# Layer 0 attention: the transposes of the probabilities get a PSUM bank of their own, and the shared ring shrinks from four banks to three

## The diff under test

T leaves the ring. Its four transposes always write bank 7, under semaphores of their own: t_done when they are done, t_free when VectorE has read them. So a T waits for VectorE's read of the T just before it. All other steps share a ring of three banks (0, 1, 6), so that each waits for the third such step before it, with T no longer counted. The order of steps on every engine, and the instructions that compute, stay as they were. A waits for the same reads of VectorE as before, by the new semaphore.

```diff
--- before.py
+++ after.py
@@ -192,14 +192,14 @@
 
     nc, ps = chip.nc, chip.psum
     C = float(K0) ** -0.5
-
-    NACC = 4
-    acc = lambda n: ps[:, (0, 1, 6, 7)[n % NACC], :]
+    NACC = 3
+    acc = lambda n: ps[:, (0, 1, 6)[n % 3], :]
     s_bank = lambda g: ps[:, 2 + 2 * (g % 2):4 + 2 * (g % 2), 0:KW]
-    t_bank = lambda n: acc(n).rearrange("p (k n) -> p k n", k=4)
+    T_BUFS = 1
+    t_bank = lambda g: ps[:, 7, :].rearrange("p (k n) -> p k n", k=4)
     ORDER = layer0_orders()
     done = lambda it: [(i, s) for i in range(-1, it + 1) for s in ORDER[i]]
-    USE = {key: n for n, key in enumerate(x for x in done(LOOPS) if x[1][0] in 'VAQKOCLPBFGT')}
+    USE = {key: n for n, key in enumerate(x for x in done(LOOPS) if x[1][0] in 'VAQKOCLPBFG')}
     HI = {key: n for n, key in enumerate(x for x in done(LOOPS) if x[1][0] in 'VAQKCF')}
     att_of = lambda i: i // (2 * NQ)
     half_of = lambda i: i // NQ % 2
@@ -239,11 +239,11 @@
         split = {n: sem(f"w{n}_split") for n in 'qkvo'}
         ld_x, ld_ctx = [sem(f"ld_x{h}") for h in range(2)], [sem(f"ld_ctx{h}") for h in range(2)]
         (ld_vec, ld_rows, ident_zero, ident_ok, vec_turned, vec_ok, setup, rounded, q_rounded, k_rounded, kcols, kcols_cut, bias_set,
-         acc_full, acc_hi, acc_free, s_done, s_max, s_exp, s_sum, s_norm, t_hi,
+         acc_full, acc_hi, acc_free, s_done, s_max, s_exp, s_sum, s_norm, t_done, t_hi, t_free,
          ln_stat, ln_aggr, ln_var, ln_rstd, ln_norm, ln_hi, h_ok, b2_ok, u_ok, next_stat, next_aggr, next_var) = (
             sem(n) for n in ("ld_vec", "ld_rows", "ident_zero", "ident_ok", "vec_turned", "vec_ok", "setup", "w_rounded", "wq_rounded", "wk_rounded",
                              "bias_k_cols", "bias_k_cut", "bias_set", "acc_full", "acc_hi", "acc_free", "scores_done", "max_done", "exp_done", "inv_done", "norm_done",
-                             "turned_hi", "ln_stats", "ln_aggr", "ln_var_ok", "ln_rstd_ok", "ln_rows_ok", "ln_hi_ok", "h_ok",
+                             "turned", "turned_hi", "turned_free", "ln_stats", "ln_aggr", "ln_var_ok", "ln_rstd_ok", "ln_rows_ok", "ln_hi_ok", "h_ok",
                              "b2_added", "u_ok", "next_stats", "next_aggr", "next_var_ok"))
         R = NHV // 2
         vraw, hraw = ln_full[0:NV, 0, 0:D], ln_full[0:R, 1, 0:2 * K0].rearrange("r (t k) -> r t k", t=2)
@@ -490,12 +490,14 @@
                         if k == 'T':
                             g = i * U + m
                             pe.wait_ge(s_norm, g + 1)
+                            if g >= T_BUFS:
+                                pe.wait_ge(t_free, g - T_BUFS + 1)
                             for t in range(2):
                                 for q in range(2):
-                                    mm = pe.transpose(t_bank(n)[:, 2 * t + q, :], prob[:, m % 4, q, t * P:(t + 1) * P], chip.ident[:, :])
-                            mm.then_inc(acc_full, 1)
+                                    mm = pe.transpose(t_bank(g)[:, 2 * t + q, :], prob[:, m % 4, q, t * P:(t + 1) * P], chip.ident[:, :])
+                            mm.then_inc(t_done, 1)
                         if k == 'A':
-                            pe.wait_ge(acc_free, USE[i, f'T{2 * m + 1}'] + 1)
+                            pe.wait_ge(t_free, i * U + 2 * m + 2)
                             if m == 0:
                                 pe.wait_ge(acc_free, USE[i, 'V3'] + 1)
                             for b in range(HB):
@@ -561,13 +563,13 @@
                             g = i * U + m
                             act.wait_ge(s_max, g + 1)
                             if g >= 4:
-                                act.wait_ge(acc_full, USE[(g - 4) // U, f'T{(g - 4) % U}'] + 1)
+                                act.wait_ge(t_done, g - 3)
                             for q in range(2):
                                 act.activation(prob[:, m % 4, q, 0:S + 1], s_bank(g)[:, q, 0:S + 1], ACT.Exp,
                                                bias=negm[:, m % 4, q:q + 1], accum_out=tot[:, m % 4, q:q + 1]).then_inc(s_exp, 1)
                         elif k == 'T':
-                            act.wait_ge(acc_full, n + 1)
-                            act.activation(pt_hi[:, m % 4, :].rearrange("p (k n) -> p k n", k=4), t_bank(n), ACT.Copy).then_inc(t_hi, 1)
+                            act.wait_ge(t_done, i * U + m + 1)
+                            act.activation(pt_hi[:, m % 4, :].rearrange("p (k n) -> p k n", k=4), t_bank(i * U + m), ACT.Copy).then_inc(t_hi, 1)
                         elif k == 'R':
                             query_weights(i + 1)
                         elif k == 'C':
@@ -674,7 +676,7 @@
                         elif k == 'T':
                             dve.wait_ge(t_hi, i * U + m + 1)
                             four = lambda t: t[:, m % 4, :].rearrange("p (k n) -> p k n", k=4)
-                            dve.tensor_tensor(four(pt_lo), t_bank(n), four(pt_hi).bitcast(F32), ALU.subtract).then_inc(acc_free, 1)
+                            dve.tensor_tensor(four(pt_lo), t_bank(i * U + m), four(pt_hi).bitcast(F32), ALU.subtract).then_inc(t_free, 1)
                         elif k == 'R':
                             query_weights(i + 1)
                         elif k == 'X':
```

## The computation

```python
def _cross_attention(q_in, kv_in, wq, bq, wk, bk, wv, bv, wo, bo, bias_k, bias_v):
    b, q_len, _ = q_in.shape
    t = kv_in.shape[1]
    qh = (q_in @ wq + bq).reshape(b, q_len, H, K)
    kh = (kv_in @ wk + bk).reshape(b, t, H, K)
    vh = (kv_in @ wv + bv).reshape(b, t, H, K)
    kh = jnp.concatenate([kh, jnp.broadcast_to(bias_k, (b, 1, H, K))], axis=1)
    vh = jnp.concatenate([vh, jnp.broadcast_to(bias_v, (b, 1, H, K))], axis=1)
    scale = jnp.sqrt(jnp.asarray(K, q_in.dtype))
    logits = jnp.einsum('bqhk,bthk->bhqt', qh, kh) / scale
    weights = jax.nn.softmax(logits, axis=-1)
    ctx = jnp.einsum('bhqt,bthk->bqhk', weights, vh).reshape(b, q_len, H * K)
    return ctx @ wo + bo

def _forward(x, xf_1, xf_2, ...):
    x = x + _cross_attention(_layer_norm(x, ln1_scale, ln1_offset), xf_1, wq1, ...)
    x = x + _cross_attention(_layer_norm(x, ln2_scale, ln2_offset), xf_2, wq2, ...)
    h = _layer_norm(x, ln_mlp_scale, ln_mlp_offset)
    return x + jax.nn.gelu(h @ w_fc1 + b_fc1, approximate=False) @ w_fc2 + b_fc2
```

## Baseline

| what | before |
|---|---|
| device time, median of 3 runs | 1214.11 us (1213.18 to 1214.89) |
| the profiled execution, its own time | 1214.89 us |
| span of the profile | 1212.9 us |
| TensorE busy | 1131.1 us, 93% of the span |
| VectorE, ScalarE, GpSimd busy | 67%, 53%, 56% |
| granted TensorE clock, 30 to 680 us | 1.00 |
| TensorE idle just before the T transposes (L495), until GpSimd's normalisation (L375) | 12.5 us, in 11 waits, longest 1.6 us |

### One profiled run, no edit

One profiled execution on the slowest core, in us unless ns is written; L12 is line 12 of the kernel. 1 busy time (PEld: TensorE's weight loads), 2 busy tenths in 40 slices (PEclk: granted clock), 3 DMA queues, 4 the chain that ended last, 5 costly groups with the idle time before them and its releaser, 6 DMA issues. The chain is left out here.

```text
span 1212.9 us, 20661 instructions
## 1 busy us (share of the span) xinstructions
PE 1131.1 (93%) x7404; PEld 887.4 (73%) x7404; DVE 810.2 (67%) x1984; ACT 646.4 (53%) x1451; POOL 683.5 (56%) x744
## 2 busy tenths in 40 slices
PE   5999999999999999999999996989588999999996
PEld 4888888988888888888878883444366666667674
DVE  6777666686667766667766647689656656666774
ACT  3655654666556545655565321531235655687764
POOL 3656654676646656656676212377115555565874
PEclk9999999999999999999999997999799999999999
DMA  6111210221022102210220200000020100000000
GB/s 220 54 44 44 70 53 19 70 70 53 19 70 70 53 19 70 70 45 27 70 70 19 81 11 18 1 1 0 1 62 1 36 1 2 1 2 1 11 10 19
DMA packets 35335, 47.23 MB, mean 39 GB/s; under 512 B 3929, under 2 KB 22306, under 8 KB 35234
## 3 DMA queue, kind: packets, MB, share of 16 engines
q1 hardware_dynamic: 34864, 45.00, 11.6%
q10 hardware_dynamic: 370, 0.91, 0.2%
HBM read 44.85 MB, written 1.05 MB: 38 GB/s over the span
## 5 line engine op out<-in xcount | busy, mean ns | idle before, releaser
L372 POOL TENSOR_TENSOR a_prob<-a_prob,a_inv_total 128x512 f32<-128x512 f32 x128 | 144.1, 1126 | 200.9 <-DVE a_inv_total L673 200.9
L2017 POOL TENSOR_TENSOR scores<-scores,neg_max 128x512 f32<-128x512 f32 x144 | 147.4, 1040 | 79.7 <-DVE neg_max L1888 79.5
L566 ACT ACTIVATE a_prob<-psum,a_neg_max 128x257 f32<-128x257 f32 x256 | 119.0, 472 | 103.1 <-DVE a_neg_max L670 102.5
L1811 ACT ACTIVATE prob_T<-psum 128x512 f32<-128x512 f32 x192 | 113.1, 599 | 35.6 <-PE psum L1732 34.1
L1732 PE MATMUL psum<-ident,scores 128*128 128x128 f32 x768 | 117.8, 280 | 1.5 <-POOL scores L2017 1.5
L1732 PEld LDWEIGHTS psum<-ident,scores 128*128 128x128 f32 x768 | 85.7, 141 | 36.7 <-issue 16.3
L1888 DVE CUSTOM_DVE_ANT_0 scores<-psum,ctx_rows 128x256 f32<-128x256 f32 x256 | 93.5, 420 | 18.9 <-PE psum L1719 9.3
L677 DVE TENSOR_TENSOR a_probT_lo<-psum,a_probT_hi 128x512 fp32r<-128x512 f32 x128 | 88.0, 687 | 24.3 <-ACT a_probT_hi L570 24.0
L495 PE MATMUL psum<-ident,a_prob 128*128 128x128 f32 x512 | 77.2, 273 | 12.8 <-POOL a_prob_bias L375 12.5
L670 DVE TENSOR_REDUCE a_neg_max<-psum 128x2 f32<-128x514 f32 x128 | 87.4, 683 | 1.3 <-PE psum L417 1.3
L415 PE MATMUL psum<-a_k_hi,a_q_hi 128*128 128x258 f32 x256 | 78.6, 307 | 4.3 <-ACT a_prob L566 1.8
(11 more groups left out here) (359 smaller groups left out, 3333.1 us busy)
## 6 DMA issues: line engine op xcount, KB each, us to landing
wk_raw<-in_L_xattn_wk SPq DMA_DIRECT2D x16, 512.0 KB, 6.4
wq_raw<-in_L_xattn_wq SPq DMA_DIRECT2D x16, 512.0 KB, 5.7
wv_raw<-in_L_xattn_wv SPq DMA_DIRECT2D x16, 512.0 KB, 3.7
wo_raw<-in_L_xattn_wo SPq DMA_DIRECT2D x16, 512.0 KB, 4.0
ctx_rows<-in_ctx SPq DMA_DIRECT2D x3, 512.0 KB, 4.0
x_rows<-in_x SPq DMA_DIRECT2D x2, 512.0 KB, 9.4
ctx_rows<-in_mask_Bx1xSxS_ff SPq DMA_DIRECT2D x1, 1024.0 KB, 5.3
out_dram<-x_rows SPq DMA_DIRECT2D x4, 256.0 KB, 2.1
```

What stands on the lines that cost most here:

```text
L372: pool.tensor_tensor(prob[:, m % 4, :, 0:S], prob[:, m % 4, :, 0:S], rtot[:, m % 4, :].unsqueeze(2).to_broadcast([P, 2, S]), ALU.mult)
L566: act.activation(prob[:, m % 4, q, 0:S + 1], s_bank(g)[:, q, 0:S + 1], ACT.Exp, bias=negm[:, m % 4, q:q + 1], accum_out=tot[:, m % 4, q:q ...
L1811: act.activation(pT[:, i % PT, :], t_bank(i), ACT.Exp, scale=1.0 if on_scalar(i) else -1.0).then_inc(exp_ok, 1)
L2017: pool.tensor_tensor(sc[:, i % SC, :, :], sc[:, i % SC, :, :], m[:, i % SC, :].unsqueeze(2).to_broadcast([P, 2, S]), ALU.subtract).then_in ...
```

## Forecast, written ahead of the run

The prediction took TensorE to bound the kernel in layer 0. Its terms, 4 x 0.5 + 5 x 1.2 + 7 x 0.7 = 12.9 us, less 1 us or so for later waits, gave 1226 us, range 1218 to 1233 us.

## Measured

Run time went up by 1.0%.

| what | before | after |
|---|---|---|
| median of 4 runs each | 1213.64 us | 1225.53 us (1225.33 to 1227.66) |
| ratio | | 1.0101, 95% interval 1.0084 to 1.0118 |
| the profiled execution, its own time | 1214.89 us | 1227.55 us |
| span of the profile | 1212.9 us | 1225.7 us |
| TensorE idle just before the transposes T, until VectorE's read | none | 21.4 us, in 32 waits |

The account below looks back on a forecast made before the run.

Parts of the forecast that it names:

- TensorE is the bound: Layer 0: TensorE is busy almost all the time, so a delayed step reaches the end unless a wait behind it shrinks.
- the 1 us or so: Whole kernel: the part of the summed 12.9 us of slips that later waits were expected to take up.
- The ring of three: Steps other than T: costs little, being as long in steps without T as the ring of four with T.
- Only T5 and T7 of the eight groups: Gaps between successive T: only two of eight look too short, those ahead of T5 and T7.
- T5 slips by 0.71 us and T7 by another 0.49 us: Ordinary iteration: each T waits for VectorE's read of the T before it, so the iteration loses 1.2 us.
- About 0.5 us is lost: Four layer norm iterations: T5 slips 1.8 us, T7's 1.56 us idle for GpSimd takes most, about 0.5 us is left.
- Seven iterations: Iterations in which T7 already waited for GpSimd: only T5's 0.7 us is lost in each of seven.
- a sum of 12.9: Whole kernel: the added loss in us, 4 x 0.5 + 5 x 1.2 + 7 x 0.7, before later waits.
- The strongest way to the other side: T5's slips only replace T7's 12.5 us idle, looser ring spares a microsecond: 1213 us; no difference had chance 0.06.

## Looking back

### Why the prediction was right in its time and cause, and wrong in where it put the time

**The main cause.** The kernel takes 11.9 us more because each group of transposes now waits, in its one bank, until VectorE has read the group before it. The order leaves too little TensorE work in between at T5 in all 16 iterations (A1 and S7 behind T4), at T7 in 11 (K2 alone behind T6), and at T2 or T3 in five: 32 waits, 21.4 us. With that wait alone added to the old kernel, and its ring of four untouched, it took 1225.5 us, against 1214.9 us for the old kernel on the same chip (ratio 1.0087); with the whole change it took 1225.5 us against 1213.6 (ratio 1.0101). Below, the lag is how much later a step starts than before the change, and idle time before a T is counted from the pace of a T that waits for nothing, 0.16 us more than the profile's brackets give for each wait.

**TensorE is the bound, and a delay of it reaches the end.** Right. Its work stayed the same (1131.1 us busy before, 1133.5 after) and the span grew by 12.8 us, where the lag by the last T7 of layer 0 was 12.4 us. So the 1 us or so that the prediction took off for later waits was not taken up by any that the trace shows.

**The ring of three costs nothing.** Right. With the other steps made to wait for the third step before them, and the transposes left free, the kernel took 1214.4 us, a ratio of 1.0001 (0.9989 to 1.0013). The reason given, that the ring is as long in steps as before, holds only in part: by the order of steps, 82 of the 332 steps that have one to wait for (V0, O0 and O1 in nearly all iterations) now wait for a later step than before. They cost nothing either.

**Only T5 and T7 of the eight groups come too early.** Incomplete. T2 waited 1.5 us in two iterations and T3 0.5 us in two and 1.5 us in the last, all for the read of the group before: 5.5 of the 21.4 us. Little of it was left at T7: iterations in which T2 waited added 0.20 and 0.13 us to the lag where their like without that wait added -0.09 and -0.17, those in which T3 waited added 0.75 and 0.74 where their like added 0.73 and 0.76, and the last added 0.5.

**T5 slips by 0.71 us and T7 by another 0.49 us in an ordinary iteration.** Right. Each slip was read as the end of VectorE's read plus a signal, less the old start of the next T. In the trace after, TensorE stands 0.72 us before T5, where it had not stood, and 0.69 before T7, where it had stood 0.21. Each ordinary iteration lost 1.27 us on average (8.9 us over seven). The second slip adds to the first because T6, and with it T6's read, runs behind T5 on TensorE: in one such iteration T5 began 4.01 us later than before the change, T6's read ended 4.03 us later, and T7 began 4.53 us later. T7's old wait gave nothing back either, as VectorE works in order: it takes the maximum of the last scores behind T5's read, and the exponentials and GpSimd's normalisation hang on that maximum. That maximum began 4.03 us later too (226.56 us against 222.53). With the wait before T5 alone, idle time before T7 in these iterations stayed at 0.20 us instead of vanishing.

**About 0.5 us is lost where VectorE makes the layer norm's rows.** Right in its mechanism, low in size: it was 0.75 us (3.0 us over four). In two of them T5 slipped by 0.96 us, in two T3 and T5 together by 1.8, where the prediction gave 1.8 us to all four, and that replaced T7's old idle time of 0.95 and 1.72 us; what was lost is T7's new idle time of 0.7 us. The prediction had 0.5, as it took T6's read from the old timeline, 0.35 us behind T7's start; measured from the lag at the iteration's beginning, that read came 0.2 us later still (270.54 us, against 265.76 before and a lag of 4.55).

**Seven iterations in which T7 already waited lose T5's 0.7 us.** This step was wrong, and so was its twin, that only five were ordinary. The prediction divided 11 waits for GpSimd among the iterations by their number and took the rest as if they were alike. Three of these waits stood before T3 or T6. The trace before has four iterations with VectorE's layer norm work, and another four in which T7 stood 1.65 us for GpSimd, because GpSimd had extra work of its own ahead (the remainder of the normed rows, 2.55 us for its two instructions). Those four lost 0.1 us in all: GpSimd's last normalisation did not depend on when T5 ran, so T5's slip only used up T7's idle time. The ordinary ones, at 1.27 us, were seven and not five. In place of 4.9 us from seven and 6.0 us from five the runs showed 8.9 us from seven, 0.1 from four and 0.5 from the last. The errors cancelled by luck: with 3.0 us in place of 2.0 from the layer norm four, 12.4 us in the trace stand against a sum of 12.9, and the times show 11.9 us, which is just what was forecast.

**The strongest way to the other side was that T5's slips merely replace the idle time before T7.** It happens, but only in part. With the wait before T5 alone TensorE stood 13.5 us before T5, and the idle time before T7 fell from 13.5 us to 6.8; the kernel took 5.6 us more. With the wait before T7 alone it took 6.0 us more. The second figure has two falls of TensorE's clock in it (below), so the kinds of iteration tell more: one wait alone added 0.74 us and the other alone 0.44 us to the lag of an ordinary iteration, against 1.16 with the wait before every T of the old kernel, and 0.19 and 0.47 against 0.65 with VectorE's layer norm rows. The slips add in both kinds.

The Trainium skill, page "Perfetto Trace Analysis", section "Matmuls", says that independent matmul groups should rotate through different PSUM banks, so that reading one out overlaps the next group's matmuls. The trace after agrees for T: of its 128 groups in one bank 32 waited, 21.4 us in total, 27 of them as T5 or T7. Where the work of other steps between two groups was long enough, as between T5 and T6, the one bank cost nothing.

### What to carry to other kernels

When a buffer loses its neighbours, the price is read pair by pair: compare the end of the last read of each use with the start of the next in the old timeline, add one signal, and count only the pairs in which the read ends late. Then ask what the next wait behind it hangs on. If it hangs on the delayed engine, as T7's hung on T6's read and on VectorE's queue, the slips add; if it hangs on an engine that is busy with something else, as GpSimd was, the second wait pays for the first. Look at one iteration of every kind, and at every pair in it, before multiplying, since the total can come right with the kinds wrong.

### What the runs showed of the hardware that was not expected

**Behind an idle time of about 2 us TensorE's clock fell in some places and stayed up in others.** With the new wait before T7 alone, T7 stood 1.97 us in one iteration, and these matmuls followed (timeline of that kernel):

```profile
267.73 0.76 PE L498 MATMUL psum<-ident,a_prob 128*128 128x128 f32 x4 [1.97 <-DVE a_probT_lo L680]
...
268.71 0.63 PE L416 MATMUL psum<-a_ctxT_lo,a_wk_hi 128*128 128x512 f32 x1
...
269.99 0.63 PE L416 MATMUL psum<-a_ctxT_lo,a_wk_hi 128*128 128x512 f32 x1
...
271.06 0.41 PE L416 MATMUL psum<-a_probT_lo,a_v_hi 128*128 128x256 f32 x1
...
272.00 0.28 PE L416 MATMUL psum<-a_probT_lo,a_v_hi 128*128 128x256 f32 x1
```

A 512-column matmul took 0.63 us where it takes 0.39, then a 256-column one 0.41, and 0.28 from 272 us on. Its windows, with the granted clock as the last but two column:

```profile
core 0: us, PE busy (x) PEld busy (x) DVE busy (x) ACT busy (x) POOL busy (x), PEclk, DMA share, GB/s
262.00:268.00 6.00, 4.03 (x21) 2.95 (x20) 5.16 (x11) 3.86 (x10) 4.17 (x6) 1.00 0.24 80
268.00:272.00 4.00, 4.00 (x17) 3.42 (x16) 1.22 (x3) 1.29 (x2) 0.87 (x1) 0.57 0.03 11
272.00:278.00 6.00, 5.78 (x49) 5.61 (x48) 3.65 (x6) 3.06 (x7) 3.75 (x4) 1.00 0.02 4
```

The mean of 0.57 over four microseconds is mostly the lower level, 1.2 GHz, between stretches at 2.4 GHz. It cost 1.6 us there and 1.6 us at the same place of another iteration, more than the wait itself had added (0.4 us). The kernel before stood up to 1.6 us at that place and its clock did not fall. In the MLP that closes layer 0 all six kernels (before, after, and the four with waits added) stand 2.0 us once; the kernel before then lost its clock:

```profile
715.07 0.36 PE L415 MATMUL psum<-a_wv_hi,a_q_hi 128*128 128x256 f32 x1 [2.01 <-DVE a_k_hi L756]
...
716.07 0.42 PE L415 MATMUL psum<-a_wv_hi,a_q_hi 128*128 128x256 f32 x1
...
719.15 0.28 PE L415 MATMUL psum<-a_v_hi,a_k_hi 128*128 128x256 f32 x1
```

```profile
core 0: us, PE busy (x) PEld busy (x) DVE busy (x) ACT busy (x) POOL busy (x), PEclk, DMA share, GB/s
712.00:724.00 12.00, 9.99 (x67) 9.52 (x66) 3.92 (x9) 1.11 (x2) 0.00 (x0) 0.86 0.00 1
```

while the old kernel with only the waits of the shorter ring added, which stood 2.02 us at the same place, kept it. Its line for the same window:

```profile
712.00:724.00 12.00, 9.98 (x78) 9.36 (x77) 5.36 (x12) 1.38 (x2) 0.00 (x0) 1.00 0.01 1
```

0.86 against 1.00 over 12 us is 1.7 us of time. The same idle time can thus end with or without a fall: at this place the kernels before, after and with the wait before T5 alone lost their clock, and the other three kept it. Executions of one kernel differ too, though where their clocks fell is not on record: of the five of the kernel after, three have spans of 1223.4 to 1223.6 us at a mean granted clock of 0.988, and two 1225.7 us at 0.985. The Trainium skill, page "TensorE: Matmul & The Clock Gate", section "What's actually happening", describes a gate that sets the clock by how busy the array has been lately; these rows agree with that, as the clock fell behind idle time and rose again in dense work.

**The same read released T5 with two different delays.** With the change, T5 and T7 began 0.15 us behind VectorE's read (224.51 to 224.66 us in one iteration). With the same wait put on the old semaphore of the old kernel, they began 0.06 us behind it. T4's read and T5 there:

```profile
223.67 0.69 DVE L680 TENSOR_TENSOR a_probT_lo<-psum,a_probT_hi 128x512 fp32r<-128x512 f32 x1 [0.32 <-ACT a_probT_hi L573]
...
224.42 0.66 PE L498 MATMUL psum<-ident,a_prob 128*128 128x128 f32 x4 [0.47 <-DVE a_probT_lo L680]
```

The two kernels differ in the semaphore and in the order: with the change TensorE waits for GpSimd first and for VectorE second, and the old kernel with the added wait does it the other way round. GpSimd's signal tells the two apart, as its semaphore is the same in both. In the four places where T7 stood for GpSimd it began 0.06 to 0.08 us behind it with the change (312.32 to 312.40 us in one of them), where that wait comes first, and 0.14 to 0.16 us behind it in the other kernel, where it comes second:

```profile
311.74 0.19 POOL L375 TENSOR_TENSOR a_prob_bias<-a_prob,a_inv_total 128x2 f32<-128x2 f32 x1
...
312.08 0.63 PE L498 MATMUL psum<-ident,a_prob 128*128 128x128 f32 x4 [0.72 <-POOL a_prob_bias L375]
```

So the longer delay goes with the place of the wait and not with the semaphore: in these kernels the wait that comes second in TensorE's program took 0.09 us longer to release a T. Why is not shown, and no run changed the order alone. Over the 32 waits for VectorE it is 2.9 us by estimate (32 x 0.09), against the 2.5 us between 21.4 and 18.9.
